# First-layer FP4 weights made from f16 codes and split scales that DMA spreads, with a reordered joint between the layers

### What does this kernel compute?

```python
def dequant_nvfp4(W_packed, scales, block=32):      # two codes per byte, low nibble first
    idx = stack([W_packed & 15, W_packed >> 4 & 15], -1).reshape(N, -1)
    return (LUT[idx].reshape(N, K // block, block) * scales[:, :, None]).reshape(N, K)

xn = layernorm(x)                                   # x: 4 x 512 x 256
s = attention(xn, Wq, Wk, Wv) @ Wo.T + bo           # causal, 16 heads of 16
gate, up = xn @ Wg.T, xn @ Wu.T                     # 2048 hidden
g = silu((gelu(gate) * up) @ Wd.T)
x = x + s * g                                       # end of layer 0
xn = layernorm(x)                                   # layer 1: 16 heads of 128, mixture of 16 experts
...
```

### What was edited?

The scales come as one array of 128 x 384 f32 values, one per block, instead of three of 128 x 2048. ScalarE multiplies them by 2^14 and rounds them to bf16, GpSimd takes the f16 remainder, both are stored to DRAM, and DMA reads with a broadcast axis spread them back over the partitions. A code's bits, shifted into place, are read as an f16 number; VectorE multiplies them by either scale part, in 16-bit operands, which gives the high and the low part of the weights at once: no other engine touches them after the packing. Codes and scales are loaded apart; the first stack is issued ahead of the scales of unit 1. Unit 1 moves to step 0 and unit 2 to step 1; unit 0 is unpacked behind the raw parts.

At the layer's end the last down product runs ahead of the second half of the output product, the filler matmuls there go, and both high parts of the layer norm are made by ScalarE. The own columns are chosen by TensorE from the layer norm's parts instead of by VectorE from the turned activations, and in layer 1's first steps VectorE and ScalarE take head 0's softmax ahead of later projections.

```diff
+            return {0: [1], 1: [2], 4: [3], 6: [4], 8: [5]}.get(s, [])
...
                 def load_codes(u):
                     m, half = UNITS[u]
                     cols = slice(half * HALF0, (half + 1) * HALF0)
-                    sp.dma_start(fp4.codes[m][:, cols], A[f"codes{m}"][:, cols]).then_inc(fp4_loaded[u], 16)
-                    sp.dma_start(fp4.scales[m][:, cols], A[f"scales{m}"][:, cols]).then_inc(fp4_loaded[u], 16)
+                    if u >= LOADS:
+                        sp.wait_ge(codes_loaded[u % LOADS], 16 * (u // LOADS))
+                    sp.dma_start(fp4.codes[m][:, cols], A[f"codes{m}"][:, cols]).then_inc(codes_loaded[u % LOADS], 16)
+
+                def spread_scales(u):
+                    m, half = UNITS[u]
+                    cols = slice(half * HALF0, (half + 1) * HALF0)
+                    if u >= LOADS:
+                        sp.wait_ge(scales_loaded[u % LOADS], 32 * (u // LOADS))
+                    for a in range(2):
+                        src = rows[a][m][:, cols].rearrange("g (r n) -> g r n", r=1).broadcast_to([GROUPS, SPREAD, HALF0])
+                        sp.dma_start(fp4.scales[a][m][:, cols], src).then_inc(scales_loaded[u % LOADS], 16)
 
                 def stack(half):
 
...
                         sp.dma_start(qs[r:r + 2, 2 * g:2 * g + 2, :].rearrange("a m (t q) -> a (m t) q", q=P),
                                      nmT[16 * par:16 * par + 16, g, :]).then_inc(nm_rows[g], 16)
 
+                sp.dma_start(fp4.each[:, :, :], A["scales"].rearrange("p (m n) -> p m n", m=3)).then_inc(each_loaded, 16)
                 w0 = A["wqkv0"].rearrange("(c p) n -> p c n", p=P)
                 sp.dma_start(qst[:, :, 0:2 * D], w0[:, :, 0:2 * D]).then_inc(qk_loaded, 16)
                 sp.dma_start(qst[:, :, 2 * D:3 * D], w0[:, :, 2 * D:3 * D]).then_inc(vo_loaded, 16)
                 sp.dma_start(ost, A["wo0"].rearrange("(c p) n -> p c n", p=P)).then_inc(vo_loaded, 16)
                 load_codes(0)
                 load_codes(1)
+                for a, part in enumerate((fp4.each_hi, fp4.each_lo)):
+                    sp.wait_ge(each_split[a], 2 - a)
+                    sp.dma_start(rows[a].rearrange("m g (s n) -> (g s) m n", n=P), part[:, :, :]).then_inc(each_out, 16)
+                sp.wait_ge(each_out, 32)
+                spread_scales(0)
                 sp.dma_start(mine[:, :], A["mine"]).then_inc(other, 16)
                 sp.dma_start(bost, A["bo0"]).then_inc(other, 16)
                 stack(0)
+                spread_scales(1)
                 load_codes(2)
+                spread_scales(2)
                 stack(1)
 
                 maxima_in(0)
                 for u in range(3, len(UNITS)):
                     load_codes(u)
+                    spread_scales(u)
                 maxima_in(1)
                 maxima_in(2)
 
-                for nib in range(2):
-                    sp.wait_ge(w_lo[nib], len(UNITS))
+                sp.wait_ge(w_done, 4 * len(UNITS))
 
                 sp.wait_ge(qkvo_lo, 4)
                 for i, (w, m) in enumerate(pieces):
...
-                pool.wait_ge(qk_loaded, 16)
-                pool.wait_ge(vo_loaded, 32)
-                for i, cols in enumerate((slice(0, 2 * D), slice(2 * D, 3 * D))):
+                pool.wait_ge(each_split[0], 2)
+                pool.tensor_tensor(fp4.each_lo[:, :, :], fp4.each[:, :, :], fp4.each_hi[:, :, :],
+                                   ALU.subtract).then_inc(each_split[1], 1)
+                for i, (cols, loaded, count) in enumerate(((slice(0, 2 * D), qk_loaded, 16), (slice(2 * D, 3 * D), vo_loaded, 32))):
+                    pool.wait_ge(loaded, count)
                     pool.wait_ge(qkvo_hi, i + 1)
                     pool.tensor_tensor(wqkv[:, 1, :, cols], qst[:, :, cols], wqkv[:, 0, :, cols],
                                        ALU.subtract).then_inc(qkvo_lo, 1)
                 pool.wait_ge(qkvo_hi, 3)
                 pool.tensor_tensor(wo[:, 1, :, :], ost, wo[:, 0, :, :], ALU.subtract).then_inc(qkvo_lo, 1)
-                for nib in range(2):
-                    unit_lo(pool, 0, nib)
-
-
-                pool.wait_ge(bits, 2 * UNIT_STEPS)
-                pool.wait_ge(scaled, 1)
-                m, half = UNITS[1]
-                for nib in range(2):
-                    pool.tensor_tensor(w_full(1, nib), fp4.byte[:, nib, :].bitcast(FP8),
-                                       fp4.scales[m][:, half * HALF0:(half + 1) * HALF0], ALU.mult).then_inc(w_ready, 1)
-                for nib in range(2):
-                    unit_lo(pool, 1, nib)
                 for s in range(STEPS):
                     h = s - 1
...
+                                mm = split_product(pe, X[i][:, (t % 2) * D:(t % 2 + 1) * D],
+                                                   [[oT[:, cc, a, tile_cols(t)] for a in range(2)]],
+                                                   [[wo[:, a, cc, :] for a in range(2)]], False, cc == DC - 1)
+                            return mm
+
+                        for i in range(2):
+                            output_product(0, i)
+                        for j in range(2):
+                            down(f - 1, (2 * j, 2 * j + 1))
                         pe.wait_ge(ot_done, 2)
                         for i in range(2):
-                            for t in (2 * i, 2 * i + 1):
-                                mm = split_product(pe, X[i][:, (t % 2) * D:(t % 2 + 1) * D],
-                                                   [[oT[:, cc, a, tile_cols(t)] for a in range(2)] for cc in range(DC)],
-                                                   [[wo[:, a, cc, :] for a in range(2)] for cc in range(DC)], False, True)
-                            mm.then_inc(wo_mm, 1)
-                            if i == 0:
-                                for j in range(2):
-                                    down(f - 1, (2 * j, 2 * j + 1))
+                            output_product(1, i).then_inc(wo_mm, 1)
                         fill(X[2], NORM_FILL)
                         pe.wait_ge(gp_r, NCH0)
                         for j in range(2):
                             ln1.tensor(pe, j)
-                        fill(X[2], COPY_FILL)
+                        pe.wait_ge(qkvo_hi, 6)
+                        pe.wait_ge(e_q, 2)
+                        for a in range(2):
+                            for c2 in range(DC):
+                                for j in range(2):
+                                    for k in range(SHARERS):
+                                        pe.matmul(FB[a][:, c2 * OWN + j * P:c2 * OWN + (j + 1) * P], parts1[:, j, a, k, c2, :],
+                                                  own[:, k, :], start=k == 0, stop=k == SHARERS - 1, skip_group_check=True)
                     elif 0 <= f - 1 and s != TURN_STEP:
                         down(f - 1, range(NT))
...
                 def unit_pack(u):
                     m, half = UNITS[u]
-                    act.wait_ge(fp4_loaded[u], 32)
+                    act.wait_ge(codes_loaded[u % LOADS], 16 * (u // LOADS + 1))
                     if u >= 2:
-                        act.wait_ge(w_ready, 2 * u - 3)
-                    act.activation(fp4.packed[:, u % 2, :].bitcast(U8),
+                        act.wait_ge(code_ready, u - 1)
+                    act.activation(fp4.packed[:, u % 2, :],
                                    fp4.codes[m][:, half * HALF0:(half + 1) * HALF0].bitcast(U8)[:, 0:4 * HALF0:4],
                                    ACT.Copy).then_inc(pack_done, 1)
-
-                def unit_hi(u, nib):
-                    act.wait_ge(w_ready, 2 * u + nib + 1)
-                    act.activation(w_target(u, nib)[0], w_full(u, nib), ACT.Copy).then_inc(w_hi, 1)
 
                 act.wait_ge(made, 1)
...
+                act.wait_ge(each_loaded, 16)
+                act.activation(fp4.each[:, :, :], fp4.each[:, :, :], ACT.Copy, scale=CODE_SCALE).then_inc(each_split[0], 1)
+                act.wait_ge(each_split[0], 1)
+                act.activation(fp4.each_hi[:, :, :], fp4.each[:, :, :], ACT.Copy).then_inc(each_split[0], 1)
                 act.wait_ge(qk_loaded, 16)
                 act.activation(wqkv[:, 0, :, 0:2 * D], qst[:, :, 0:2 * D], ACT.Copy).then_inc(qkvo_hi, 1)
                 ln.copy_out(act, 0)
                 act.wait_ge(vo_loaded, 32)
                 act.activation(wqkv[:, 0, :, 2 * D:3 * D], qst[:, :, 2 * D:3 * D], ACT.Copy).then_inc(qkvo_hi, 1)
-                unit_pack(0)
                 for i, ch in enumerate(CHUNK_ORDER):
                     act.wait_ge(qk_mm, i + 1)
                     act.activation(raw[:, 0, ch, :], psum[i][:, :], ACT.Copy,
                                    scale=SC if ch < 2 else 1.0).then_inc(raw_hi, 1)
-                    if i == 1:
-                        unit_pack(1)
-                        m, half = UNITS[1]
-                        scale = fp4.scales[m][:, half * HALF0:(half + 1) * HALF0]
```

(129 more changed lines are left out.)

38 lines of the change are left out of this document (9 added, 29 removed).

### Where does the old version spend its time?

How to read it: one execution, slowest core, us unless ns; L and a number is a source line. 1 busy time by engine, 2 the same in 40 slices (tenths; PEclk the granted TensorE clock), 3 DMA queues, 4 the chain that set the end, 5 groups by cost and what they waited for, 6 DMA issues and landing times. The chain is left out here.

```text
span 368.3 us, 7280 instructions; the slowest of 8 cores (361.7 to 368.3 us)
## 1 busy us (share of the span) xinstructions
PE 312.1 (85%) x2735; PEld 207.9 (56%) x2735; DVE 294.2 (80%) x640; ACT 213.0 (58%) x370; POOL 193.0 (52%) x117
## 2 busy tenths in 40 slices
PE   6935569999699888999887999689799979889994
PEld 2421125445245545656435877477678778777883
DVE  5396975999998967687868878999998873999864
ACT  3563375487529556674347766467587853555421
POOL 7328446557637654761136646444477581767000
PEclk9985557989769999999989999999999999999999
DMA  7757670000000301320051231313322442352000
GB/s 178 220 130 234 164 273 2 2 3 1 0 3 2 114 4 60 113 61 0 2 206 47 81 105 60 80 38 101 137 88 91 115 150 89 100 170 97 2 2 28
DMA packets 16007, 30.87 MB, mean 84 GB/s; under 512 B 2146, under 2 KB 11236, under 8 KB 15972
## 3 DMA queue, kind: packets, MB, share of 16 engines
q1 hardware_dynamic: 15972, 30.40, 27.4%
HBM read 28.53 MB, written 1.84 MB: 82 GB/s over the span
## 5 line engine op out<-in xcount | busy, mean ns | idle before, releaser
L86 PE MATMUL bank<-s_xT,b_wffn 128*128 128x512 f16 x192 | 52.6, 418 | 4.8 <-DVE b_g L990 4.8
L539 POOL TENSOR_TENSOR b_pT<-b_ex,b_pT 128x1280 f16<-128x1280 f32 x16 | 43.2, 2697 | 14.6 <-ACT b_pT L389 14.6
L1253 POOL TENSOR_TENSOR a_pn<-a_ex,a_pn 128x768 f16<-128x768 f32 x16 | 26.4, 1649 | 44.4 <-DVE a_pn L1530 44.4
L1135 POOL TENSOR_TENSOR s_w<-s_stage_pieces,s_w 128x1600 f16<-128x1600 f32 (+2 forms) x13 | 39.4, 3029 | 15.5 <-ACT s_w L1126 15.1
L802 ACT ACTIVATE b_ex<-bank 128x512 f32<-128x512 f32 (+1 forms) x48 | 21.7, 525 | 31.5 <-PE bank L599 29.3
L377 POOL TENSOR_TENSOR b_hT<-b_gp,b_hT 128x512 f16<-128x512 f32 x15 | 21.1, 1409 | 31.8 <-ACT b_hT L808 31.8
L86 PE MATMUL bank<-s_xo,s_w 128*128 128x256 f16 x300 | 35.2, 273 | 0.0
L86 PEld LDWEIGHTS bank<-s_xT,b_wffn 128*128 128x128 f16 x192 | 18.1, 104 | 26.5 <-issue 6.5
L86 PEld LDWEIGHTS bank<-s_xo,s_w 128*128 128x128 f16 x300 | 29.4, 98 | 3.4
L891 DVE CUSTOM_DVE_ANT_0 b_masked<-bank,b_causal 128x512 bf16<-128x512 f32 (+1 forms) x64 | 27.2, 484 | 3.6 <-PE bank L569 3.6
L569 PE MATMUL bank<-b_ks,b_qs 48*128 48x512 f16 (+1 forms) x64 | 16.6, 378 | 12.6 <-DMA b_ks<-qk_stacks 9.9
(11 more groups left out here) (229 smaller groups left out, 762.2 us busy)
## 6 DMA issues: line engine op xcount, KB each, us to landing
s_stage_pieces<-in_w SPq DMA_DIRECT2D x8, 800.0 KB, 4.9
fp_codes<-in_codes SPq DMA_DIRECT2D x6, 512.0 KB, 8.7
fp_scales<-in_scales SPq DMA_DIRECT2D x6, 512.0 KB, 9.6
s_stage_pieces<-in_w SPq DMA_DIRECT2D x4, 768.0 KB, 4.8
b_stage<-in_wqk SPq DMA_DIRECT2D x4, 512.0 KB, 3.9
s_stage_pieces<-in_wo SPq DMA_DIRECT2D x4, 512.0 KB, 3.5
s_stage_pieces<-in_wqk SPq DMA_DIRECT2D x4, 512.0 KB, 4.1
qk_stacks<-b_raw SPq DMA_DIRECT2D x12, 128.0 KB
```

What stands on the lines that cost most here:

```text
L86: mm = pe.matmul(out, lhs[c][a], rhs[c][b], start=start and c == 0 and i == 0, stop=stop and c == n - 1 and i == 2, skip_group_check=True)
L539: pool.tensor_tensor(pT[:, h % 2, 1, :], ex[:, h % 2, :], pT[:, h % 2, 0, :], ALU.subtract).then_inc(p_lo, 1)
L1135: eng.tensor_tensor(lo, full, hi, ALU.subtract).then_inc(self.lo_done, 1)
L1253: pool.tensor_tensor(pn[:, n % 2, 1, :], ex[:, n % 2, :], pn[:, n % 2, 0, :], ALU.subtract).then_inc(pn_lo, 1)
```

### How fast was the old version?

| | before |
|---|---|
| time, median of 3 runs | 369.88 us (368.38 to 371.25) |
| the profiled execution's own time | 370.04 us |
| its span (slowest core, the page's) | 368.3 us |
| spans of the eight cores | 361.7 to 368.3 us |
| TensorE matmul busy | 312.1 us, 85% |
| VectorE busy | 294.2 us, 80% |
| ScalarE busy | 213.0 us, 58% |
| GpSimd busy | 193.0 us, 52% |
| VectorE busy from 80 to 100 us | 19.49 of 20 us |
| TensorE busy from 20 to 30 us | 1.56 of 10 us |
| granted TensorE clock from 30 to 50 us | 0.50 of full speed |

### What was expected?

TensorE's wait for stacked keys bounded the start, VectorE the unit steps, one dependent chain the joint. Gains of 1 + 5 + 2.5 + 0.5 = 9 us gave 361.0 us, range 353.5 to 367.5.

### Faster or slower?

New time over old: 1.0044, so close to no change.

| | before | after |
|---|---|---|
| time, median of 20 runs | 369.85 us | 371.22 us |
| ratio of the times, 95% interval | | 1.0044 (1.0025 to 1.0064) |
| the profiled execution's own time | 370.04 us | 372.38 us |
| its span (slowest core) | 368.3 us | 370.5 us |
| mean span of its eight cores | 365.9 us | 367.7 us |

The kernel became slower by 0.4%, although every engine has less to do.

A forecast was written before the change was run, and what follows sets the result against it.

The forecast's parts named there:

- the start: Kernel's start: unit 0's packing leaves its 3.98 us wait, but SyncE waits for scale rows before the stack; 1 us gain.
- the loop's unit steps: Loop steps limited by VectorE: making a late unit was to shorten by 1.7 us, for three units 5 us.
- the joint of the layers: Own columns to first query's low part: two copies replace 2.7 us of choosing, the mask leaves the path; 2.5 us gain.
- the first layer's end: End of the first layer: the earlier down product and one rounding less add 0.5 us.
- Units 1 and 2: Made later, they were to cost VectorE about as much as the f32 forms in step 0 did.
- The strongest way to slower: Scale-row stores land late behind codes, attention starts some 10 us later, VectorE's products stall beside GpSimd: about 375 us; slower 0.08.
- The operation that joins codes and signs: VectorE's OR in making a unit, sized at 0.69 us; the four 16-bit products were sized by it.
- the byte operations: VectorE's four double-width byte operations in making a unit, at most 0.56 us each.
- the forecast of 5 to 5.7 us on VectorE: VectorE's time to make one late unit, at most 5.7 us, nearer 5 as starts overlap, against 7.1 before.

### Why was the prediction wrong?

The prediction gave 361.0 us, and the kernel took 371.2, no faster than before. It summed four gains: 1 us at the start, 5 us in the loop's unit steps, 2.5 us at the joint of the layers and 0.5 us at the first layer's end.

**The main cause of the outcome is one small load of row maxima, queued too far back.** The softmax's first score product needs it. In the kernel after it stands in SyncE's order behind the second stack, and behind 1.5 MB of codes and spread scales, and TensorE waited 9.49 us for it in place of 2.26. With that one load moved ahead of the second stack and nothing else changed, the kernel took 363.95 and 365.14 us; with only the codes and scales of unit 2 moved behind it, 364.89 us. Either brings the mean span from 366.9 to about 359 us.

**The start, counted as a gain of 1 us, failed.** The step reads: unit 0's packing leaves its wait, but SyncE waits for the scale rows before the stack, so 1 us of gain is left. It followed the queue as far as the first stack and no farther. Even there the sign was wrong: on the mean of the cores the first maxima score, which needs the first stack, came at 31.29 us, 29.33 before, a loss of 2.0. But the softmax's scores begin with the maxima's load, which stands behind the second stack, and there 7.7 us were lost in the mean of the cores. The start as a whole was a loss of 10.5 us up to VectorE's first gelu product (chunk 0 of the feed-forward part). The load went out 7.1 us late; 1.9 us of this were there when the first large load behind the first stack went out, and 5.3 came in the large loads and the second stack. Putting the first stack ahead of the wait for the scale rows won nothing: unit 0's scales then stood ahead of the maxima too, and the first scores came at 49.29 us (48.66 without).

**Units 1 and 2, counted as costing nothing by their move, were the other part of it.** In the kernel before VectorE worked on unit 2 while the maxima travelled and the first scores were made, so that 3.2 us more of waiting, made by 1 MB of further loads ahead of them, moved chunk 0 by only 0.2 us and the time by a ratio of 1.0014 (0.9979 to 1.0049). In the kernel after unit 1 fills only the first part of a longer wait, VectorE idles 7.29 us, and unit 2 follows, with two operations held by GpSimd's subtractions (2.65 us for 0.41, 3.01 for 0.68): chunk 0 comes 14.7 us behind the first scores, 11.9 before. This 2.8 us is not won by moving unit 2 a step later: with the maxima ahead of the stack, that brought chunk 0 forward by 3.7 us and put layer 1's start back by 5.8, since TensorE then waited 7.06 us for the down weights.

**The strongest way to slower, in which scale rows land late, the stack and attention start some 10 us later and 16-bit products stall beside GpSimd, to 375 us, was close in the start's loss and in the stalls and wrong in its path.** The first stack's keys were 2.0 us late on the mean, the load of the maxima 7.1. The chance of 0.08 was for slower by over 1%; the outcome, 0.4% slower, falls in the band within 1%, which had 0.12. That it lies so near zero is a coincidence of 10.5 us lost and 8.7 gained.

**The other gains came out near their size in sum, in part by luck.** From chunk 0 to chunk 15 the kernel after gains 5.5 us (5 forecast), to the start of layer 1 another 1.6 and to the end 1.6, 3.2 together for the 3.0 forecast of the layer's end and the joint. The joint's chain itself shrank from 4.8 to 2.9 us, 1.9 in place of 2.5. The operation that joins codes and signs was taken at 0.69 us, its time before, but it now covers twice the elements and took 1.22; the byte operations took 0.41 in place of at most 0.56, which made up for it. Per unit the forecast of 5 to 5.7 us on VectorE held for unit 3 (5.7) and not for unit 4 (7.0, with products of 1.53 and 1.66 us in place of 0.68, against 7.1 before); the four steps from unit 3 to unit 5 took 30.9 us in place of 35.5, so that other waits in them shrank too, which no run takes apart. So the sum of the loop was met, although unit 4 itself gave 0.1 us on VectorE and not the 1.7 counted for each unit. With the load out of the way the gains reach the end: layer 1 begins at 177.6 us, 4.3 earlier than before the change, and the mean span of 359.1 us is 5.8 below before's.

**What the queue's length came from.** Two things add up. In order: the small load is held by what is undrained ahead of it in the queue; issued at 41.02 us behind the scales, with the second stack early, it still held TensorE until 51.59. In rate: spread reads, alone or with the last codes among them, kept 0.49 to 0.53 of the DMA engines busy at 141 to 165 GB/s, where the 128-row loads of before had 0.93 to 1.01 at 272 to 299. With 1 MB more of such loads, 2 MB in all, ahead of the maxima, the kernel before took 16.2 us from the first of them to the issue of the maxima's load; the kernel after took 18.2 with its 1.5 MB. With the spread's outermost axis at 16 entries in place of 8 this was 16.2 us again, the first scores came 2.6 us earlier and the mean span was 364.6 in place of 366.9 us. The Trainium skill, page "DMA: Bandwidth & Descriptors", section "Why a DMA increments its semaphore by 16 and not by 1", says that a DMA runs on the largest number of engines up to 16 that divides the sizes of both sides' slowest axes longer than 1, which for 8 groups outermost is 8 of 16; the shares of 0.49 to 0.53 agree. More engines were not the whole of the rate: while the first of these loads drained (28 to 34 us, mean of the cores) the spreads with 16 entries moved 188 GB/s at a share of 0.93, those with 8 entries 174 at 0.75, and the kernel before 242 at 0.74. Why spread reads stay slower is open. How the 7.7 us divide between order and rate is only bounded, since the two overlap: of them the maxima's load ahead of the stack won 7.1, unit 2's loads behind it 5.7, and the 16 entries 2.6.

The idleness has one more price that the runs show without separating it: TensorE's granted clock, which falls to 0.50 (1.2 GHz) while it waits, is back near full speed from 70 us on in the kernel after (0.94 on core 3), from 60 us on in the kernel before (1.00 on core 5).

### What carries over to other kernels?

A load that the next product needs is held by whatever is still undrained ahead of it in its queue: when bulk loads are moved, follow the queue to the last small load that the critical engine waits for, not only to the first. And price a broadcast read by the rate at which a trace shows it drain, not by its bytes alone. Before counting work as moved at no cost, see which wait it filled in its old place, and what fills that wait afterwards.

### What did the runs show of the hardware?

- Broadcast reads with 8 entries on their outermost axis kept half of the DMA engines busy (0.53 nearly alone at 141 GB/s, 0.49 and 0.53 with some codes among them), with 16 entries in a like mix 0.93 and 0.64. The rate rose far less than the share: 188 GB/s against 174 from 28 to 34 us on the mean of the cores.
- A load of a few rows, issued behind 1.5 MB of other loads on the same queue, ended TensorE's wait over 10 us later (41.02 to 51.59 us); with the second stack just ahead of it, 3.1 us later (39.84 to 42.95). While the queue was filled, one issue on SyncE took 1.7 in place of 0.6 us.
- VectorE's 16-bit operations with both sides in SBUF stretched beside GpSimd's subtractions, 0.41 to 2.65 us and 0.68 to 3.01 us. Each ended less than its own length after the subtraction: 59.63 us behind 59.34, and 64.94 behind 64.39. The Trainium skill, page "SBUF — State Buffer", section "SBUF: two separate sides", says that GpSimd and VectorE share a pair of ports as an exclusive lock; against a GpSimd operation that reads SBUF it binds VectorE's operations in a two-port mode or with two SBUF inputs, and whichever starts first holds it for its whole instruction. The trace agrees.
